# First output stage: the second layer's moments on VectorE, and the next stage's weights loaded and split there

## The edit

The moments' `bn_stats` move from the second `front` into the first `mix`. There VectorE takes the three of unit u - 2 between `normed` and the low half of unit u, and those of the last two units at the end. The weights and the group shares of the second `front` are loaded in `mix` behind the third unit's load. ScalarE scales and rounds the weights in six pieces, in units 3 to 8, between the high half of the next unit and the accumulators of its own; GpSimd takes the low half of the weights in one instruction behind them. The buffers and semaphores that both phases use are made by `next_front`, around both. In the second `front` these steps are now under `if layer == 0`, and `load_q` no longer waits for the weights.

```diff
+def next_front(nc, ctx):
+    def sem(name):
+        return ctx.enter_context(nc.semaphore(name))
+
+    return NextFront(
+        w_hi=ctx.enter_context(nc.sbuf_tensor("w_hi1", [128, CT, 3 * C], F16)),
+        w_lo=ctx.enter_context(nc.sbuf_tensor("w_lo1", [128, CT, 3 * C], F16)),
+        share=ctx.enter_context(nc.sbuf_tensor("share1", [128, CT, C], F32)),
+        stats=ctx.enter_context(nc.sbuf_tensor("stats1", [128, CT * B * NA, 6], F32)),
+        w_in=sem("w_in1"), w_steps=sem("w_steps1"), w_lo_ready=sem("w_lo_ready1"), share_in=sem("share_in1"))
...
 def front(...):
...
-            for i in range(CT * B):
-                t, b = i // B, i % B
-                if layer == 0:
+            if layer == 0:
+                for i in range(CT * B):
+                    t, b = i // B, i % B
                     dve.wait_ge(x_in[i], 16)
-                for a in range(NA):
-                    at = b * TOK + a * UNIT
-                    last = nc.vector.bn_stats(stats[:, i * NA + a, :], x[:, t, at:at + UNIT])
-            link(last)
+                    for a in range(NA):
+                        at = b * TOK + a * UNIT
+                        last = nc.vector.bn_stats(stats[:, i * NA + a, :], x[:, t, at:at + UNIT])
+                link(last)
...
 def mix(...):
...
+    w_next = ctx.enter_context(nc.sbuf_tensor("w1", [128, CT, 3 * C], F32))
+    W_FROM = 3
...
             load(1)
             load(2)
+            sp.dma_start(given.share[:, :, :], dram["share"]).then_inc(given.share_in, 16)
+            sp.dma_start(w_next[:, :, :], dram["w1"].rearrange("(t p) n -> p t n", p=128)).then_inc(given.w_in, 16)
...
+            pool.wait_ge(given.w_steps, 2 * CT)
+            nc.gpsimd.tensor_tensor(given.w_lo[:, :, :], w_next[:, :, :], given.w_hi[:, :, :],
+                                    ALU.subtract).then_inc(given.w_lo_ready, 1)
...
+            def moments(u):
+                dve.wait_ge(added, u + 1)
+                for t in range(CT):
+                    nc.vector.bn_stats(given.stats[:, t * UNITS + u, :], x[:, t, u * UNIT:(u + 1) * UNIT])
...
                 nc.vector.tensor_tensor(normed[:, :, :], factor[:, 0:CT, 0:UNIT], heads[:, u % 3],
                                         ALU.mult).then_inc(normed_ready, 1)
+                if u >= 2:
+                    moments(u - 2)
                 dve.wait_ge(normed_hi_ready, u + 1)
...
                 nc.vector.tensor_tensor(dst, mixed[:, u % 2], dst, ALU.add).then_inc(added, 1)
+            moments(UNITS - 2)
+            moments(UNITS - 1)
...
                 if u + 1 < UNITS:
                     high(u + 1)
+                part = u - W_FROM
+                if 0 <= part < CT:
+                    act.wait_ge(given.w_in, 16)
+                    nc.scalar.activation(w_next[:, part], w_next[:, part], ACT.Identity,
+                                         scale=W_SCALE).then_inc(given.w_steps, 1)
+                elif CT <= part < 2 * CT:
+                    act.wait_ge(given.w_steps, CT)
+                    nc.scalar.activation(given.w_hi[:, part - CT], w_next[:, part - CT],
+                                         ACT.Identity).then_inc(given.w_steps, 1)
```

More of the change, by code:

```diff
@@ L1 @@
 from contextlib import ExitStack
+from dataclasses import dataclass
 import numpy as np
@@ L137, in split_halves, with front @@
     return halves[:, 0::2], halves[:, 1::2]
-def front(nc, ctx, x, values, layer, dram, sem):
+@dataclass
+class NextFront:
+    w_hi: object
+    w_lo: object
+    share: object
+    stats: object
+    w_in: object
+    w_steps: object
+    w_lo_ready: object
+    share_in: object
+def next_front(nc, ctx):
[7 more added lines that the diff above has]
+        w_in=sem("w_in1"), w_steps=sem("w_steps1"), w_lo_ready=sem("w_lo_ready1"), share_in=sem("share_in1"))
+def front(nc, ctx, x, values, given, layer, dram, sem):
     regs = REGS if layer == 0 else 0
@@ L145, in front @@
     THIRD = TOK // 3
-    w_hi = ctx.enter_context(nc.sbuf_tensor(f"w_hi{layer}", [128, CT, 3 * C], F16))
-    w_lo = ctx.enter_context(nc.sbuf_tensor(f"w_lo{layer}", [128, CT, 3 * C], F16))
     if layer == 0:
+        w_hi = ctx.enter_context(nc.sbuf_tensor("w_hi0", [128, CT, 3 * C], F16))
+        w_lo = ctx.enter_context(nc.sbuf_tensor("w_lo0", [128, CT, 3 * C], F16))
+        share = ctx.enter_context(nc.sbuf_tensor("share0", [128, CT, C], F32))
+        stats = ctx.enter_context(nc.sbuf_tensor("stats0", [128, CT * B * NA, 6], F32))
         w = ctx.enter_context(nc.sbuf_tensor("w0", [128, CT, 3 * C], F32))
@@ L153, in front @@
         q = ctx.enter_context(nc.sbuf_tensor("bias_q", [128, 2, 2, B, TOK], F16))
-        w = q[:, 0].rearrange("p s b n -> p (s b n)").bitcast(F32)[:, 0:CT * 3 * C].rearrange("p (t n) -> p t n", t=CT)
+        w_hi, w_lo, share, stats = given.w_hi, given.w_lo, given.share, given.stats
         slot = ctx.enter_context(nc.sbuf_tensor("bias_slot", [128, 2, 2, ALL], F16))
@@ L161, in front @@
     normed = ctx.enter_context(nc.sbuf_tensor(f"gn_out{layer}", [128, 3, THIRD], F32))
-    stats = ctx.enter_context(nc.sbuf_tensor(f"stats{layer}", [128, CT * B * NA, 6], F32))
     chan = ctx.enter_context(nc.sbuf_tensor(f"chan{layer}", [128, CT * B, 2], F32))
-    share = ctx.enter_context(nc.sbuf_tensor(f"share{layer}", [128, CT, C], F32))
     means = ctx.enter_context(nc.sbuf_tensor(f"means{layer}", [128, CT, B], F32))
@@ L182, in front @@
     x_in = [sem(f"x_in{layer}_{i}") for i in range(CT * B if layer == 0 else 0)]
[L183 to L186, removed]
+    share_in = sem("share_in0") if layer == 0 else given.share_in
+    w_in = sem("w_in0") if layer == 0 else None
+    w_steps = sem("w_steps0") if layer == 0 else None
+    w_lo_ready = sem("w_lo_ready0") if layer == 0 else given.w_lo_ready
     regs_in = sem("regs_in") if layer == 0 else None
@@ L333, in _ @@
                                  dram["x"][t * 128:(t + 1) * 128, b * TOK:(b + 1) * TOK]).then_inc(x_in[i], 16)
-            sp.dma_start(share[:, :, :], dram["share"]).then_inc(share_in, 16)
-            sp.dma_start(w[:, :, :], dram[f"w{layer}"].rearrange("(t p) n -> p t n", p=128)).then_inc(w_in, 16)
             if layer == 0:
+                sp.dma_start(share[:, :, :], dram["share"]).then_inc(share_in, 16)
+                sp.dma_start(w[:, :, :], dram["w0"].rearrange("(t p) n -> p t n", p=128)).then_inc(w_in, 16)
                 sp.dma_start(reg_rows[:, :].rearrange("p (t n) -> p t n", n=REGS),
@@ L403, in _ @@
                 if layer == 1 and i == 2:
-                    sp.wait_ge(w_lo_ready, 1)
                     for pair in range(2):
@@ L497, in _ @@
         def _(act):
[L498 to L501, removed]
             if layer == 0:
+                act.wait_ge(w_in, 16)
+                nc.scalar.activation(w[:, :, :], w[:, :, :], ACT.Identity, scale=W_SCALE).then_inc(w_steps, 1)
+                act.wait_ge(w_steps, 1)
+                nc.scalar.activation(w_hi[:, :, :], w[:, :, :], ACT.Identity).then_inc(w_steps, 1)
                 act.wait_ge(regs_in, 16)
@@ L655, in _ @@
         def _(pool):
-            pool.wait_ge(w_steps, 2)
-            nc.gpsimd.tensor_tensor(w_lo[:, :, :], w[:, :, :], w_hi[:, :, :], ALU.subtract).then_inc(w_lo_ready, 1)
             if layer == 0:
+                pool.wait_ge(w_steps, 2)
+                nc.gpsimd.tensor_tensor(w_lo[:, :, :], w[:, :, :], w_hi[:, :, :], ALU.subtract).then_inc(w_lo_ready, 1)
                 pool.wait_ge(regs_hi_ready, 1)
@@ L1220, in _, with mix @@
             each_stage(pool, stage)
-def mix(nc, ctx, x, layer, dram, sem):
+def mix(nc, ctx, x, given, layer, dram, sem):
     w = ctx.enter_context(nc.sbuf_tensor(f"ow{layer}", [128, CT, C], F32))
@@ L2091, in build @@
             values = first.enter_context(nc.sbuf_tensor("values", [128, HEADS, B * TILES + 1, VW], F16))
-            phase(front, x, values, 0)
+            phase(front, x, values, None, 0)
             phase(attention, x, values, 0)
-            phase(mix, x, 0)
-        phase(front, x, None, 1)
+        with ExitStack() as second:
+            given = next_front(nc, second)
+            phase(mix, x, given, 0)
+            phase(front, x, None, given, 1)
         phase(attention_full, x)
```

## The program it belongs to

```python
def _gn(v, G=32, eps=1e-05):
    B_, H_, W_, C_ = v.shape
    g = v.reshape(B_, H_, W_, G, C_ // G)
    m = jnp.mean(g, axis=(1, 2, 4), keepdims=True)
    s = jnp.var(g, axis=(1, 2, 4), keepdims=True)
    return ((g - m) / jnp.sqrt(s + eps)).reshape(v.shape)

x = x + _L0_conv_ref(_gn(x), L0_conv_registers, L0_conv_qkv_w, L0_conv_qkv_b, L0_conv_out_w, L0_conv_out_b)
x = x + _L1_conv_ref(_gn(x), L1_conv_qkv_w, L1_conv_qkv_b, L1_conv_proj_w, L1_conv_proj_b, L1_conv_rel_pos_h, L1_conv_rel_pos_w)
```

## Where the time went without the edit

| what | value |
| --- | --- |
| median of 3 runs | 3177.81 us |
| lowest and highest | 3173.26 and 3178.23 us |
| the profiled execution, its own time | 3173.97 us |
| its span | 3172.2 us |
| busy share of PE, DVE, ACT, POOL | 90%, 77%, 64%, 55% |

### Profiler output for the unedited kernel

One profiled execution on the slowest core, in us unless ns is written; L12 is line 12 of the kernel. 1 busy time (PEld: TensorE's weight loads), 2 busy tenths in 40 slices (PEclk: granted clock), 3 DMA queues, 4 the chain that ended last, 5 costly groups with the idle time before them and its releaser, 6 DMA issues. The chain is left out here.

```text
span 3172.2 us, 84223 instructions
## 1 busy us (share of the span) xinstructions
PE 2850.6 (90%) x34200; PEld 1862.6 (59%) x34200; DVE 2427.4 (77%) x5315; ACT 2027.8 (64%) x3866; POOL 1741.1 (55%) x1441
## 2 busy tenths in 40 slices
PE   3895999997669974999999999999999999999977
PEld 2453777774335531666666666666666666666654
DVE  6754888785666533888888888888888888888854
ACT  3433676664334432777777777777777777777764
POOL 3452555552020021777777777777777777777762
PEclk9996999998889986999999999999999999999989
DMA  3426555555526857333332222222222223333115
GB/s 144 157 91 143 141 140 138 137 138 157 199 76 195 225 135 202 66 62 55 64 57 52 52 52 52 52 52 52 52 52 52 52 52 59 63 62 58 23 43 150
DMA packets 219847, 302.00 MB, mean 95 GB/s; under 512 B 134394, under 2 KB 172884, under 8 KB 213972
## 3 DMA queue, kind: packets, MB, share of 16 engines
q1 hardware_dynamic: 219460, 296.62, 38.4%
HBM read 196.56 MB, written 92.64 MB: 91 GB/s over the span
## 5 line engine op out<-in xcount | busy, mean ns | idle before, releaser
L1796 POOL TENSOR_TENSOR fprob_low<-fprob 128x768 f16<-128x768 f32 x864 | 1251.0, 1469 | 547.6 <-ACT fprob L1760 547.6
L1760 ACT ACTIVATE fprob<-fscores 128x768 f32<-128x768 f32 x1296 | 1048.6, 809 | 277.2 <-PE fscores L1637 240.2
L1817 DVE TENSOR_REDUCE fpart_max<-fmax_acc 128x1 f32<-128x384 f32 x1728 | 919.1, 557 | 240.9 <-PE fmax_acc L1608 199.2
L1608 PE MATMUL fmax_acc<-fk_m,fq_m 128*128 128x384 f16 x2592 | 845.3, 327 | 30.2 <-DMA fident<-in_ident 27.3
L1635 PE MATMUL fscores<-fq_a,fk_a 128*128 128x384 f16 x2592 | 842.1, 325 | 10.8 <-DMA fk_m<-in_one_m 10.8
L1637 PE MATMUL fscores<-fq_b,fk_b 97*128 97x384 f16 x2592 | 846.9, 327 | 0.0
L1662 PE MATMUL fout_acc<-fv,fprob 128*128 128x65 f16 x7776 | 610.4, 191 | 3.0 <-POOL fprob_low L1796 2.4
L1663 PE MATMUL fout_acc<-fv,fprob_low 128*128 128x33 f16 x7776 | 593.4, 178 | 1.2 <-issue 1.2
L1662 PEld LDWEIGHTS fout_acc<-fv,fprob 128*128 128x128 bf16 x7776 | 541.2, 97 | 90.4 <-POOL fprob_low L1796 3.7
L1663 PEld LDWEIGHTS fout_acc<-fv,fprob_low 128*128 128x128 f16 x7776 | 486.5, 96 | 78.4 <-issue 1.4
L1796 DVE TENSOR_TENSOR fprob_low<-fprob 128x768 f16<-128x768 f32 x432 | 426.4, 987 | 5.9 <-ACT fprob L1760 5.9
(11 more groups left out here) (138 smaller groups left out, 4266.4 us busy)
## 6 DMA issues: line engine op xcount, KB each, us to landing
q_a<-q_hi SPq DMA_DIRECT2D x48, 432.0 KB, 5.8
fq_a<-q_hi SPq DMA_DIRECT2D x48, 432.0 KB, 7.8
q_a<-q_lo SPq DMA_DIRECT2D x24, 432.0 KB, 7.5
row_bias<-bias_slot SPq DMA_DIRECT2D x24, 432.0 KB, 7.3
col_bias<-bias_slot SPq DMA_DIRECT2D x72, 144.0 KB, 4.8
fq_a<-q_lo SPq DMA_DIRECT2D x24, 432.0 KB, 8.7
fq_a<-col_bias SPq DMA_DIRECT2D x24, 432.0 KB, 17.0
fq_b<-row_bias SPq DMA_DIRECT2D x24, 432.0 KB, 5.8
```

Of the source, the lines that this page charges most:

```text
L1608: nc.tensor.matmul(max_acc[:, piece_bank(g, u, j), 0:PIECE], q_m[:, b, tile * 128:(tile + 1) * 128], k_m[:, b, piece * PIECE:(piece + 1) * ...
L1760: nc.scalar.activation(prob[:, (n * STEPS + k) % RING, :].rearrange("p (j n) -> p j n", j=2), scores[:, 2 * (k % 2):2 * (k % 2) + 2, 0:UNI ...
L1796: engine.tensor_tensor(prob_low[:, slot, :], prob[:, slot, :], prob[:, slot, :].bitcast(BF16)[:, 1::2], ALU.subtract).then_inc(done, 1)
L1817: nc.vector.reduce_max(part_max[:, u % 2, j // PIECES, j % PIECES:j % PIECES + 1], max_acc[:, piece_bank(g, u, j), 0:PIECE], axis=AX.X).th ...
```

## Expected

The output stage was bound by a four-step ring of 5.27 us per unit, the next stage's start by the moments; -16.6 + 5.8 + 0.5 = -10.3 us took 3177.8 to 3167.5 us, 8 times in 10 between 3161.5 and 3173.5.

## Timing with the edit

The kernel needs nearly the same time, 0.17% less.

The kernel takes 3167.42 us after the change, median of 17 runs, where the kernel before takes 3173.88 us over 17 runs (its first three gave 3177.81). The ratio is 0.9983, 95% interval 0.9975 to 0.9991: about 5.4 us faster, between 2.9 and 7.9. The profiled execution took 3161.24 us with a span of 3159.5 us.

A forecast was written before the change was run, and what follows sets the result against it.

The forecast's parts named there:

- The 16.6 us of `bn_stats` at the start of the next stage leave the path: Start of the next stage: 36 moment instructions stand alone on the path with TensorE waiting; removing them saves 16.6 us.
- The `bn_stats` nearly fit the idle time of VectorE: Output stage: a unit's three take 1.38 us against a 1.23 us wait, adding 0.05 us to ten units, 0.5 us.
- The six pieces of the weights on ScalarE lengthen six periods by 5.8 us in all: Output stage, between high half and mixed activations: pieces of 1.03 us, less 0.07 us overlap, cost 6 x 0.96 us.
- GpSimd's subtraction ends inside the output stage: Output stage: GpSimd's subtraction for the weights' split finishes before the stage does; no cost was charged.
- The weights' split cost nothing where it was: Next stage, before the change: the split was hidden under the moments, so moving it away was credited with no saving.
- The 1,728 KB of weights cost nothing: Output stage: the weights' transfer is asked for before transfers are at their densest; nothing was charged.

## Looking back

### Why the prediction was right in its range and too high in its gain

The forecast was 3167.5 us, a gain of 10.3 us or 0.32%. The time came out at 3167.42, but that nearness is luck: the forecast started from 3177.81 us, the median of three runs, and over 17 runs the kernel before took 3173.88. The measured gain is 0.17% (0.09 to 0.25), or 5.4 us, about half of the forecast. It falls under "within 0.2%", which was given 0.23, and not under "faster by over 0.2%", which was given 0.74, though the interval reaches into the latter. The direction and the main mechanism held. Two steps failed, both about the same GpSimd subtraction of the weights.

- The 16.6 us of `bn_stats` at the start of the next stage leave the path: right, and the main cause of the gain. The time between the last addition of the output stage and the aggregate of the moments fell from 21.42 to 4.77 us, 16.65 less. With the `bn_stats` moved alone the kernel took 0.9970 of the time before, with the weights moved alone 1.0026.
- The `bn_stats` nearly fit the idle time of VectorE, at 0.5 us in all: right in kind, a little high. Periods stayed at 5.27 us with them and without. The addition that ends a period needs ScalarE's mixed activations, and with the `bn_stats` VectorE finishes the low half at the same moment as ScalarE the activations (788.00 and 787.98 us in one period). So it just fits, with nothing left: in the kernel with the `bn_stats` moved alone VectorE was busy for 29.99 of 30.00 us. The last two units' six, 2.85 us, fit ahead of the next stage as forecast.
- The six pieces of the weights on ScalarE lengthen six periods by 5.8 us in all: the mechanism was right, the size was 6.29. A period is set by a ring of steps, each waiting for the one before: addition, `normed`, high half, mixed activations, next addition. The pieces stood inside it, between the high half and the mixed activations, and a period with a piece took 6.32 us. 0.07 us of overlap had been taken off each piece; the next activation began 1.05 us behind its start. With the pieces behind the mixed activations, where ScalarE idles for 2.69 us, the periods fell back to 5.27 us and the ratio to 0.9941.
- GpSimd's subtraction ends inside the output stage, priced at nothing: this failed. It did end there but held VectorE. The addition that met it took 6.77 us instead of 1.36, and its period 5.40 us more. TensorE then had no work for some 4 us, its granted clock fell to 0.50, and the last two periods took 1.81 us more. Together that is 7.2 us. With the subtraction moved to the next stage's start, the addition took 1.36 us again, the clock stayed at 1.00, and a copy of six numbers per partition took 5.69 us instead. The 1.81 belong to this trace: in the kernel with the weights moved alone, a hold of 6.71 us cost the last two periods 0.47.
- The weights' split cost nothing where it was, hidden under the `bn_stats`: this failed too, by 3.29 us. In the kernel before, the subtraction held the copy of the means, which is on the path, for 3.46 us instead of 0.17, and the change did save that. The row stood in the trace of before.
- The 1,728 KB of weights cost nothing: the price held, its reason did not. They were said to be asked for before the transfers are at their densest. But their transfer was issued at 765.71 us, the DMA share from 768 to 784 was 1.00 to 1.06, as high as anywhere in the stage, and they landed 12.6 us after the issue where it had been 7.8. No addition waited for a transfer even so, and with the pieces out of the ring every period ahead of the hold was 5.27 us.

So the sum should have been -16.65 + 6.29 + 5.40 + 1.81 - 3.29, which is -6.44. With -0.69 in the stage's start, where the clock rose at another moment, and 0.06 further on, that is the -7.07 us of the trace.

The hold follows the subtraction. In each of the six kernels traced, VectorE work that began while it ran took longer and ended only after it: the addition (twice), the low half, the copy of the means (twice) and a row of three `tensor_scalar`. Instructions of other kinds ran beside it at their usual pace: `bn_stats`, the aggregate, and a multiplication with one operand in PSUM. The reason is argued, as no run here looks into the port itself. The Trainium skill, in the page "SBUF — State Buffer", section "Who interferes with whom", states that the two engines share a pair of SBUF ports; that a VectorE instruction with two SBUF inputs contends with a GpSimd instruction that reads SBUF; that one in a two-port mode, which `copy` and `tensor_scalar` can enter, contends with GpSimd too; that one with at most one SBUF input outside these modes does not; and that whichever of the two comes second "fully blocks". The traces agree in both groups and in the order: each of the six holds began after the subtraction, by 1.24 to 3.48 us. So for GpSimd work placed beside VectorE it is not enough to ask how long it takes; which VectorE instruction meets it decides what it costs.

### What to carry to other kernels

Before moving GpSimd work, list the VectorE instructions that will run beside it. If one of the kinds that were held here is on the path (both operands from SBUF, a copy, a `tensor_scalar`), charge the path with the remaining length of the GpSimd instruction. Cutting the long one up, or placing it beside `bn_stats` or a multiplication from PSUM, looks like the way out; no run here tried it. When work goes into "free" time of an engine, check on which side of the ring's step it stands: six pieces of 1.05 us cost 6.3 us ahead of the step that the ring waits for, and nothing behind it. Where two moves come as one change, price each alone and then both: in the traces the `bn_stats` alone brought 10.18 us, the weights alone lost 8.85, and together they brought 7.07. With the `bn_stats` gone from the next stage, it waited 10.3 us longer for the shares' transfer and the weights' split; moving those too took that away, which paid back most of their cost in the output stage.

### What the runs showed of the hardware that was not expected

- A held VectorE instruction shows as a long one, not as idle time: 6.77 us and 6.71 for 1.36 us of work, 5.25 for 1.34, 5.69 and 3.46 for 0.17, 6.70 for 1.86, each while one GpSimd subtraction of 6.7 to 6.9 us ran.
- `bn_stats` of 128x384 fp32 took 0.46 us each in a row and ran at that pace beside the subtraction.
- A hold on VectorE can cost more than its own length, through TensorE's clock, and by an amount that varies. Behind holds of 5.41, 5.35 and 3.91 us beyond the instruction's own time the granted clock stood at 0.50 for about 10, 6 and 3.5 us, and the last two periods of the stage took 1.81, 0.47 and 0.63 us more than before. The page "TensorE: Matmul & The Clock Gate" of the Trainium skill, section "What's actually happening", names 1.2 GHz as the idle level. The 0.50 in these rows agrees: it followed stretches in which TensorE had no work.
